# Weight splits moved from GpSimd to VectorE in a two-layer transformer block, with the engine orders laid out anew

## The edit

VectorE instead of GpSimd does the 15 subtractions, with the same operands and waits. All four engine orders are new. In TensorE's, `1turn_x` (which waits for the second input's normalisation) and `0fw_q` now stand ahead of the third and fourth projection of slot 0. The pieces named here stand in the orders like this:

```diff
 ORDER = {
     "PE": """
-        0turn_x 0qk011 0qk000 0qk010 0qk001 1turn_x 0v00 1qk010 1qk001 1qk000 0v01 0turn_qk001 1v00 0fw_q 1fw_q
...
+        0turn_x 0qk000 0qk001 1turn_x 0fw_q 0qk010 0qk011 1qk000 1qk010 1qk001 0v00 1v00 1fw_q 0v01 0turn_qk001
...
     "DVE": """
-        0moments01 0normed0 0hT_high 0sumsq011 1moments01 0sumsq010 1normed0 0sumsq001 1hT_high 0cos000 0sumsq000
...
+        0moments01 0normed0 0hT_high 1moments01 0sumsq000 1normed0 0sumsq001 1hT_high 0unit000 0cos000 0unit001
...
+        1mean000 0moments11 1mean001 0normed1 0split_gate01 0split_qkv2 0split_gate00 0hn_lo0 0split_qkv0 0fw_act
+        1mean011 0product02 1mean010 0product00 0product01 0split_qkv1 0split_gate11 1h2_high00 0x_high 0res 0x_lo
+        1h2_high01 1moments10 0split_gate10 1moments11 0sumsq101 0sumsq110 1normed1 0sumsq100 0cos100 1hn_lo0 0unit101
...
+        0split_up6 0h2_high10 0split_up3 0mean110 1max111 0moments20 0h2_high11 0split_up2 0moments21 0split_up1
+        0normed2 1mean101 1mean100 0hn_lo1 1mean111 0split_up4 0split_up0 0product12 0product10 0product11 1mean110
+        1h2_high10 0split_up5 1moments20 0moments31 1h2_high11 0normed3 1moments21 0split_up7 0y_lo 1normed2 0x1b
...
     "Pool": """
-        0sin001 0sin000 0sin010 0sin011 1sin000 0split_gate11 1sin001 0split_gate10 1sin010 1sin011 0split_gate01
-        0split_qkv1 0split_qkv2 0split_qkv0 0split_gate00 0split_up0 0split_up7 0split_up3 0sin101 0split_up4 0sin100
-        0sin111 0split_up5 0split_up6 0sin110 1sin100 1sin101 0split_up1 0split_up2 0load_w 1sin110 1sin111 0causal0
-        0causal1 0sparse1 1causal0 0sparse0 1causal1 1sparse0 1sparse1""",
+        0sin000 0sin001 0sin010 1sin001 0sin011 1sin000 1sin010 1sin011 0sin101 0sin100 0sin110 0sin111 1sin101 1sin110
+        1sin100 1sin111 0load_w 0causal0 1causal1 0sparse1 0causal1 0sparse0 1causal0 1sparse0 1sparse1""",
 }
...
             def split_weight(hi, lo, weight, name):
-                nc.gpsimd.tensor_tensor(lo, weight, hi.bitcast(F32), ALU.subtract).then_inc(done[name], 1)
+                nc.vector.tensor_tensor(lo, weight, hi.bitcast(F32), ALU.subtract).then_inc(done[name], 1)
             def split_up(s, e):
-                pool.wait_ge(loaded["m_w1"], 16)
-                pool.wait_ge(loaded["m_w1_hi"], 16)
+                dve.wait_ge(loaded["m_w1"], 16)
+                dve.wait_ge(loaded["m_w1_hi"], 16)
                 split_weight(m_w1_hi[:, e], m_w1_lo[:, e], m_w1[:, e], "split_up")
...
```

More of the change, by code:

```diff
@@ L49 @@
     "PE": """
-        0turn_x 0qk011 0qk000 0qk010 0qk001 1turn_x 0v00 1qk010 1qk001 1qk000 0v01 0turn_qk001 1v00 0fw_q 1fw_q
[L51 to L68, removed]
-    "DVE": """
-        0moments01 0normed0 0hT_high 0sumsq011 1moments01 0sumsq010 1normed0 0sumsq001 1hT_high 0cos000 0sumsq000
[L71 to L84, removed]
@@ L85 @@
-    "Activation": """
[L86 to L101, removed]
@@ new lines @@
+        0turn_x 0qk000 0qk001 1turn_x 0fw_q 0qk010 0qk011 1qk000 1qk010 1qk001 0v00 1v00 1fw_q 0v01 0turn_qk001
+        0turn_qk000 0sim000 0sim001 0turn_qk010 0turn_qk011 0turn_p001 1turn_qk001 1v01 0turn_p000 1qk011 0pv001
+        0sim011 1turn_qk000 0pv000 1sim001 0sim010 0turn_p011 0turn_o000 0turn_o001 1sim000 0wo00 1turn_qk010
+        1turn_qk011 0turn_p010 0pv011 0pv010 1sim010 0fw_turn 1turn_p001 1sim011 0turn_h00 0turn_o010 0turn_o011
+        1turn_p000 0wo01 1pv000 1pv001 0turn_h01 1turn_p011 1turn_p010 1turn_o000 0fw_up 1turn_o001 0turn_hn0 1fw_turn
@@ new lines @@
+        1wo00 1pv011 1pv010 0gate_hi02 0gate02 0gate_hi00 0gate00 0gate_hi01 0gate01 1turn_o011 0down02 1turn_o010
+        0down00 0down01 0fw_down 1wo01 1turn_h00 0qk101 1turn_h01 0qk110 0qk100 0qk111 0v10 1turn_hn0 1fw_up 1gate_hi02
+        1gate02 0v11 1gate_hi00 1gate00 1gate_hi01 1gate01 0turn_qk101 1down02 1down00 1down01 1fw_down 0turn_qk100
+        1qk110 1qk101 1qk100 0turn_qk110 1qk111 0sim100 0sim101 0turn_qk111 1v10 0sim111 1v11 0sim110 0turn_p100
+        0turn_p101 1turn_qk101 0pv101 0pv100 1turn_qk110 0turn_o101 1turn_qk100 0turn_p111 1sim101 1sim100 0pv111
@@ new lines @@
+        1turn_qk111 0turn_o100 0turn_p110 1sim110 0wo10 1sim111 0pv110 0turn_h10 0turn_o111 1turn_p100 0turn_o110 0wo11
+        1turn_p110 0turn_h11 1turn_p101 1turn_p111 1pv100 1pv101 1pv110 1pv111 0turn_hn1 1turn_o101 1turn_o100
+        0gate_hi10 0gate_hi12 0gate12 0gate10 0gate_hi11 0gate11 1wo10 0down12 0down10 0down11 1turn_o111 1turn_h10
+        0xtok 1turn_o110 1wo11 1turn_h11 0turn_y 0project 1turn_hn1 0scores0 0scores1 1gate_hi10 1gate10 1gate_hi11
+        1gate_hi12 1gate12 1gate11 0up00 0up01 1down12 1down10 1down11 1xtok 0up11 0out0 0turn_comb 0up10 1turn_y 0up21
@@ new lines @@
+        1project 0expert_bias 0up31 0up20 1scores1 1scores0 0up30 0out1 1turn_comb 1up00 1expert_bias 1up01 1up10 0out2
+        0up40 1up20 1up11 1out0 0up41 1up21 0out3 1out1 0up50 1up31 1up30 1out2 0turn_w0 0up51 0turn_w1 1up40 0attend
+        0up60 1up41 0attend_out 1out3 1up51 0out4 0up61 1up50 1up61 1turn_w0 0up71 1turn_w1 0out5 1attend 0up70
+        1attend_out 0out6 1out4 1up60 1out5 1up71 1up70 1out6 0out7 1out7""",
+    "DVE": """
+        0moments01 0normed0 0hT_high 1moments01 0sumsq000 1normed0 0sumsq001 1hT_high 0unit000 0cos000 0unit001
+        0sumsq010 0sumsq011 0unit010 0cos001 1sumsq001 0cos010 0unit011 1unit001 0cos011 0max001 0max000 1cos001
+        0fw_norm 1sumsq010 1sumsq000 1cos000 0mean001 1sumsq011 1unit010 0max011 0mean000 1unit011 1cos010 0max010
+        1cos011 1unit000 1max001 0fw_unit 1max000 0h2_high00 0mean010 0mean011 1max010 1max011 0moments10 0h2_high01
+        1mean000 0moments11 1mean001 0normed1 0split_gate01 0split_qkv2 0split_gate00 0hn_lo0 0split_qkv0 0fw_act
+        1mean011 0product02 1mean010 0product00 0product01 0split_qkv1 0split_gate11 1h2_high00 0x_high 0res 0x_lo
+        1h2_high01 1moments10 0split_gate10 1moments11 0sumsq101 0sumsq110 1normed1 0sumsq100 0cos100 1hn_lo0 0unit101
+        1fw_act 0cos101 1product02 0sumsq111 1product00 1product01 0unit110 1x_high 1x_lo 0unit111 0cos110 1res
+        1sumsq101 0cos111 1sumsq110 1cos100 0unit100 0max100 1unit110 0max101 1unit101 1cos101 0max111 1sumsq100
+        1cos110 0mean101 1sumsq111 0mean100 1unit111 0max110 1cos111 1unit100 1max101 1max100 0mean111 1max110
+        0split_up6 0h2_high10 0split_up3 0mean110 1max111 0moments20 0h2_high11 0split_up2 0moments21 0split_up1
+        0normed2 1mean101 1mean100 0hn_lo1 1mean111 0split_up4 0split_up0 0product12 0product10 0product11 1mean110
+        1h2_high10 0split_up5 1moments20 0moments31 1h2_high11 0normed3 1moments21 0split_up7 0y_lo 1normed2 0x1b
+        0values 0compress 0route 1hn_lo1 0top0 0top1 1product12 1product10 1product11 0top2 0combine 1moments31 1x1b
+        1normed3 0top3 0top4 1y_lo 1values 0acc 1compress 1route 0add0 1combine 1top0 0add1 0top5 0top6 0top7 1top1
+        1top2 1top3 1acc 0add2 0top8 1add0 1top4 0mix1 1add1 0mix0 1top5 1top6 1top7 1add2 1top8 0att 0add3 1mix0 0add4
+        1mix1 0add5 1att 1add3 0add6 1add4 1add5 1add6 0add7 1add7""",
@@ new lines @@
+    "Activation": """
+        0root0 0hT_low 0xT 0squares000 0raw_q0 1root0 0inv_norm000 0squares001 1hT_low 1xT 0inv_norm001 0squares010
+        1squares000 0squares011 1raw_q0 0inv_norm010 0v_out00 1squares001 1squares010 0fw_sq 1fw_sq 0v_out01
+        0inv_norm011 1inv_norm001 0qkT001 0qkT000 1v_out00 0exp001 0exp000 1qkT001 0qkT010 1v_out01 0pT001 0qkT011
+        0pT000 1squares011 1inv_norm010 1qkT000 1inv_norm011 1inv_norm000 0exp011 0oT000 0oT001 0exp010 0pT011 0fw_root
+        1qkT010 0pT010 0h2_low00 1qkT011 1exp001 0fw_qT 1exp000 0oT011 0oT010 1pT000 1pT001 0h2_low01 1exp011 1exp010
+        0root1 1oT000 1pT011 1pT010 1oT001 0x_hn0 0gelu0 1h2_low00 1oT011 1oT010 0x_low 1fw_qT 1h2_low01 0xT_sum0
+        0squares101 0squares110 1root1 0raw_q1 0squares100 0inv_norm101 0squares111 0inv_norm110 1x_hn0 0v_out10 1gelu0
+        0v_out11 1x_low 0inv_norm111 0qkT100 1xT_sum0 1squares101 0inv_norm100 1squares110 1raw_q1 0qkT101 1squares111
+        1inv_norm101 1squares100 1inv_norm110 0qkT110 0qkT111 1v_out10 0exp100 0exp101 1v_out11 0pT101 0pT100 1qkT101
+        0exp111 1inv_norm111 1qkT100 0pT111 0oT101 1inv_norm100 0exp110 1qkT110 1qkT111 0oT100 1exp101 0pT110 0h2_low10
+        1exp100 1exp110 0oT111 0oT110 1pT100 0h2_low11 1exp111 1pT110 1pT101 0root2 1pT111 0x_hn1 1oT100 1oT101 0gelu1
+        1h2_low10 0xT_sum1 1oT111 1oT110 0root3 1h2_low11 0yT 1root2 0qk_tokens 1x_hn1 0raw0 0raw1 0route_exp 1gelu1
+        0relu01 1xT_sum1 0relu00 1root3 0relu11 1yT 0relu21 0relu10 0combT 1qk_tokens 0relu20 1route_exp 1raw0 1raw1
+        1combT 0relu30 1relu00 1relu10 1relu01 0relu40 0relu31 1relu11 1relu20 0relu41 0soft1 1relu21 0soft0 1relu31
+        1relu30 0wT0 0relu50 0wT1 1relu40 0atT 0relu51 1relu41 1soft0 1relu51 1soft1 0relu61 0relu60 1wT0 1wT1 1atT
+        1relu50 1relu60 1relu61 0relu71 0relu70 1relu71 1relu70""",
@@ L120 @@
```

(35 more changed lines are left out.)

## The computation

```python
x = L0_attn_hidden_states
xn = _layernorm(x, axis=-1)
x = x + _L0_attn_ref(xn, ...) + _L0_ffn_ref(xn, ...)   # _L0_ffn_ref: 2 depth steps, as below
xn = _layernorm(x, axis=-1)
x = x + _L1_attn_ref(xn, ...) + _L1_ffn_ref(xn, ...)
# one depth step of _L0_ffn_ref
h = shift_token(x); q, k, v = split(h @ wqkv)
q = l2norm(q) * qs; k = l2norm(k) * ksc; q, k = rotary_xpos(q, k)
x = x + local_attention(q, k, v) @ wo
h = layernorm(shift_token(x)) @ w1 + b1
a, g = split(h); x = x + (a * gelu(g)) @ w2 + b2
# _L1_ffn_ref
h = relu(einsum('td,ehd->teh', xf, w1) + b1)
expert_out = einsum('teh,edh->ted', h, w2) + b2
out = einsum('ted,te->td', expert_out, combine)        # combine: weights of the top 2 experts
```

## Where the time went without the edit

| | before |
|---|---|
| median of 3 runs | 226.75 us (226.54 to 228.16) |
| the profiled execution, its own time | 226.78 us |
| its span in the profile | 224.9 us |
| TensorE busy | 205.3 us (91%) |
| VectorE busy | 172.4 us (77%) |
| ScalarE busy | 127.9 us (57%) |
| GpSimd busy | 59.3 us (26%) |
| granted TensorE clock (share of full), cores 0 to 3 and cores 4 to 7 | 0.851 to 0.855, 0.983 to 0.992 |
| spans of these two groups of cores | 221.9 to 224.9 us, 211.4 to 214.5 us |

### Its profile

The page is one execution under the profiler, slowest core; times in us unless marked ns, Lnnn a source line. Parts: engine busy times, 40 slices in busy tenths (PEclk is TensorE's granted clock), DMA queues, the critical chain, the costliest instruction groups (busy, mean ns, idle before and its releaser), DMA issues.

```text
span 224.9 us, 4482 instructions; the slowest of 8 cores (211.4 to 224.9 us)
## 1 busy us (share of the span) xinstructions
PE 205.3 (91%) x1540; PEld 173.5 (77%) x1540; DVE 172.4 (77%) x532; ACT 127.9 (57%) x331; POOL 59.3 (26%) x66
## 2 busy tenths in 40 slices
PE   4867979999996999997999999979999998999994
PEld 4523748687884867786779788759999998999994
DVE  3499996689977489899999667689789799965322
ACT  3285534775554475875682858438636684657250
POOL 0637552048051006175642000001000720070000
PEclk9988886888887788888888888877888999999999
DMA  6999951000900000111136000000000000000001
GB/s 152 297 256 327 360 177 27 0 3 9 358 9 3 0 1 0 25 27 24 25 117 259 3 1 3 0 0 0 3 0 1 3 0 1 4 0 3 0 0 50
DMA packets 5541, 14.22 MB, mean 63 GB/s; under 512 B 477, under 2 KB 3343, under 8 KB 5135
## 3 DMA queue, kind: packets, MB, share of 16 engines
q1 hardware_dynamic: 4655, 7.66, 11.4%
q0 software_dynamic: 576, 5.68, 7.2%
q10 hardware_dynamic: 288, 0.59, 1.1%
HBM read 12.60 MB, written 0.26 MB: 57 GB/s over the span
## 4 chain that ended last, share of the span: by engine, by line
PE 53%; DVE 34%; issue 7%; ACT 2%; DMA 1%; POOL 1%; DVEq 0%; POOLq 0%; ACTq 0%
PE ps L958 43%; PE ps L961 6%; DVE bufC L649 5%; PE ps L965 4%; DVE bufB L649 4%; DVE qk_n L759 4%; DVE ssq L670 2%; DVE newt L649 2%; DVE bufB L654 2%; DVE newt L668 2%; DVE ssq L787 2%; DVE top L654 1%; DMA ident<-in_ident 1%; DVE qk_n L760 1%; DVE fast L894 1%
## 5 line engine op out<-in xcount | busy, mean ns | idle before, releaser
L401 POOL TENSOR_TENSOR bufA<-bufB,tab_sin 128x512 f32<-128x512 f32 x16 | 22.6, 1418 | 52.2 <-DVE bufB L649 48.5
L602 ACT ACTIVATE qkT<-ps,small 128x256 f32<-128x256 f32 x64 | 25.5, 476 | 12.8 <-PE ps L958 12.7
L958 PE MATMUL ps<-m_w,qkT 128*128 128x128 f32 x256 | 31.7, 281 | 0.1
L958 PEld LDWEIGHTS ps<-m_w,qkT 128*128 128x128 f32 x256 | 30.2, 196 | 0.7 <-DVE fast L894 0.5
L958 PEld LDWEIGHTS ps<-qkT 64*64 64x64 f32 (+1 forms) x192 | 17.1, 174 | 6.2 <-issue 5.8
L958 PE MATMUL ps<-qkT 64*64 64x128 f32 (+1 forms) x192 | 21.0, 312 | 0.0
L958 PE MATMUL ps<-x_hi,m_w_hi 128*128 128x256 f32 x64 | 20.7, 323 | 0.0
L961 PE MATMUL ps<-ident,bufB 128*128 128x128 f32 x104 | 17.8, 307 | 1.4 <-DVE bufB L945 0.9
L958 PE MATMUL ps<-x_hi,m_w_lo 128*128 128x256 f32 x64 | 18.3, 286 | 0.0
L958 PE MATMUL ps<-x_lo,m_w_hi 128*128 128x256 f32 x64 | 18.3, 286 | 0.0
L894 DVE SCALAR_TENSOR_TENSOR fast<-ps,comb,fast 128x128 f32<-128x128 f32 x32 | 9.5, 345 | 10.7 <-PE ps L958 10.5
(11 more groups left out here) (202 smaller groups left out, 499.4 us busy)
## 6 DMA issues: line engine op xcount, KB each, us to landing
m_w_hi<-in_m_w POOLq DMA_DIRECT2D x1, 2048.0 KB, 18.2
m_w<-in_m_w SPq DMA_DIRECT2D x1, 2048.0 KB, 9.3
m_w<-in_m_w POOLq DMA_DIRECT2D x1, 2048.0 KB, 9.4
vmix<-v SPq DMA_DIRECT2D x8, 130.0 KB, 2.2
wqkv<-in_wqkv SPq DMA_DIRECT2D x3, 256.0 KB, 6.6
m_w<-in_wqkv SPq DMA_DIRECT2D x1, 768.0 KB, 22.1
wqkv_hi<-in_wqkv POOLq DMA_DIRECT2D x1, 768.0 KB, 12.3
m_w<-in_w SPq DMA_DIRECT2D x1, 684.0 KB, 13.5
```

What stands on the lines that cost most here:

```text
L401: nc.gpsimd.tensor_tensor(bufA[:, j, hs].rearrange("p h (a n) -> p h a n", a=2), halves[:, :, ::-1], tab, ALU.mult).then_inc(done["sin"], 1)
L602: last = nc.scalar.activation(hbuf[:, s, e % 2, 2 * t + i, :], ps[s][:, 1 - t, S * i:S * (i + 1)], ACT.Relu, bias=m_b1[:, e, 2 * t + i:2 * ...
L958: return nc.tensor.matmul(out, a, b, start=start, stop=stop, skip_group_check=shared)
```

## A guess before measuring

No single engine bounds: to about 105 us a chain of waits between TensorE and VectorE, later a nearly full TensorE. 226.75 less 4.2 us of stall plus 1.6 us for splits gave 224.15, predicted as 224.2 us, range 220.5 to 228.3.

## On the chip

Change in run time: -8.9%.

The changed kernel takes 207.88 us as the median of 10 runs, against 228.46 us before, measured 10 times beside it; the ratio is 0.911, with a 95% interval of 0.905 to 0.916. The prediction was 224.2 us, with 220.5 to 228.3 us as its range.

The account below looks back on a forecast made before the run.

Parts of the forecast that it names:

- The early wait of TensorE for the second input: At the early projections: waiting after two projections instead of four was taken as free, since VectorE sets the pace there.
- That TensorE is nearly full after about 105 us: Later part of the kernel: TensorE nearly full, 14.85 of 15 us at 120 to 135 us.
- The stall of VectorE behind splits, 4.2 us on the chain: Four tiny VectorE operations, from 66.29 and 97.22 us on, stretched beside GpSimd's weight splits; 4.2 us of stall goes away.
- 1.6 us for the splits' own time on VectorE: Charge of 0.8 us between first layer's norm and gate products, and 0.8 us around the second norm.
- The later pair of stretched operations, from 97.22 us on: Two VectorE operations of 128x8 on the chain, taking 1.16 and 1.21 us, counted as stall behind splits.
- The 9.5 us of work forecast for VectorE: VectorE gets 11 subtractions of 512 columns and four of 342, 9.5 us, mostly where it has room.
- with their stalls: The sixteen rotary products stay on GpSimd and their stalls stay too; no saving was counted.
- The other side: Splits delay norms and softmax, first projections slip 1 to 2 us, late expert weights: 229 us; slower by over 1%: 0.18.

## Looking back

### Why the time fell by 20.6 us, and where the prediction was wrong

The main cause of the measured outcome is TensorE's granted clock: the change moved two early projections of TensorE behind a wait, and with that most executions lost the cores that ran at 0.81 of full clock for 140 us and more. Before, every recorded execution (33 of 33) had at least one pair of cores with a mean clock near 0.85; in the trace such a core falls to 0.81 of full at 12.5 to 13.1 us and stays there, but for drops to 0.50 of 3.4 us, until 172 or 173 us. After, 8 of 14 executions had none. With the early wait for the second input alone put back behind four projections, the changed kernel took 223.3 us instead of 207.9 us, with low cores in 7 of 7 executions. The second cause is VectorE's stalls beside GpSimd, which the change took from 16.3 to 3.9 us on a full-clock core; such cores went from 214.7 to 204.1 us, and that this came from the stalls is argued from the traces, since only the moved splits were run by themselves (212.9 us).

Point by point:

- **The early wait of TensorE for the second input, now after two projections instead of four, was taken to be free.** This is the step that failed, and it is worth 15.4 us (223.3 us with the late wait put back, 207.9 us without). The argument looked only at waits: VectorE sets the pace there, so TensorE may do two projections more or less ahead of its wait. That is true of the waits: full-clock cores took 203.5 us with the late wait and 204.1 us with the early one. But the dense projections that TensorE does by about 13 us decide whether its clock falls there for some 160 us. Two real projections put into the idle gap brought the low cores back (223.2 us, 6 of 6 executions); identity products of about the same length in the same gap did not (0 of 8; the 214.4 us come from pairs that fell only later, at about 138 us in the trace). With four warm-up products instead of ten they went away with the late wait (211.7 us, 0 of 6), and in the otherwise old kernel (220.9 us, 0 of 6, against 228.2 us).
- **Why fewer warm-up products help.** They are identity products too, which by themselves did not bring the fall; but with four of them TensorE ran at half pace for much of the four early projections, 5.1 to 6.7 us for them instead of 3.67. Over the six traced executions with four projections at this place, a pair of neighbouring cores fell to 0.81 at 12.4 to 14.4 us exactly where both had passed them in 3.67 to 3.70 us (11 pairs), and kept its clock there where one or both took 5.1 us or more (13 pairs), before's own cores 4 to 7 among them. So what counts is that both cores of a pair do these projections at full pace. This is read from the traces and fits all 24 pairs; no run changed the pace alone.
- **The clock stood in the rows and was left out.** The spans before showed 0.85 on four cores and 0.99 on four, 221.9 to 224.9 us against 211.4 to 214.5 us. The prediction took a slow core's trace for the kernel and priced nothing that could change which cores are slow. A row of spans by core that differ by 10 us with the same program is a term of the sum.
- **That TensorE is nearly full after about 105 us held in full for the low clock only.** On a low-clock core before it was busy for 15.00 of 15 us at 105 to 120 us; on a full-clock core for 12.38 us, with VectorE at 14.38 us, and only at 120 to 135 us nearly full again (14.30). With the clock up VectorE's work weighs more: full-clock cores gained 10.6 us (214.7 to 204.1), low-clock ones 3.7 us (224.3 to 220.6).
- **The stall of VectorE behind splits, 4.2 us on the chain, was about right as a mechanism and size.** With the splits alone moved, low cores went from 224.4 to 220.6 us, 3.8 us, and full-clock ones by about 2 us. The forecast of these cores' gain was 4.2 less 1.6 us for the splits' own time on VectorE, 2.6 us; the charge was not measured by itself, and is not needed to explain 3.8 us. The later pair of stretched operations, from 97.22 us on, does lie beside splits in the trace, two of them from 96.54 us on for 3.04 us. The 9.5 us of work forecast for VectorE measured 9.6 us.
- **That the sixteen rotary products stay on GpSimd "with their stalls" was wrong in its second half.** They stayed, and of 10.8 us of stalls beside them 2.7 us were left (full-clock cores). The new orders mostly set a VectorE operation that reads PSUM, or one that starts just ahead, beside a rotary product. The cosine products went from 914 to 689 ns, and TensorE's wait for them from 10.3 to 0.4 us. Such stalls depend on what runs beside what, so a new order can remove them without moving work. With the splits alone moved and the old orders kept, the cosine products still took 915 ns and the time was 224.4 us. At low clock this gain does not show: such cores took 220.6 us with the splits alone moved, and 220.6 us with the whole change.
- **The other side did not come.** A loss through splits that queue ahead of norms, or through expert weights that load late, did not show: the splits alone saved time, and the last expert weights, whose load starts at 129.0 us on a full-clock core and lands 8.1 us later, appear in no long wait of TensorE.

What the parts are worth depends on the clock and on each other. From before, the program parts bring 228.4 to 223.3 us while the clock stays low, and the clock then 15.4 us; or fewer warm-up products bring 228.2 to 220.9 us in the old program, and the program parts then 13 us. With the new orders but the splits in two blocks on GpSimd, cores took 214.6 us at clocks of 0.94 to 0.97: TensorE starved behind the stalls, and its clock fell to 0.50 twice for 6.8 us.

The Trainium skill, "TensorE: Matmul & The Clock Gate", section "Part 1: The HAM clock gate", tells of a current limiter that takes a die to 13/16 of the 2.4 GHz clock when three or more of its cores run dense products, and that operands of all zeros or ones do not trip it. 13/16 is 0.8125, and the traces show 0.81, between the two levels of 1.2 and 2.4 GHz. The identity products, mostly zeros, left the clock up at 13 us while real projections did not, which goes the same way. But here cores fell in neighbouring pairs (0 and 1, 2 and 3, 4 and 5, 6 and 7), in 2, 4, 6 or 8 at a time, and not by die: in the profiled execution cores 6 and 7 had 0.86, and cores 4 and 5 of the same die 1.00 and 0.99. That it is a current limit was not measured; that real early projections bring it and identity products do not, was.

What stays open: why 6 of 14 executions of the changed kernel still have a low pair (in the traced one it fell only at 18.2 to 18.4 us, while another pair with the same early work kept its clock); what brings the later drop to 0.81 (at about 138 us in the traced execution) that left 18 of 64 cores at a mean of 0.93 with the identity fill, and 10 of 48 with the real one; what decides whether TensorE on a core reaches its full pace before its first projections or only in the midst of them (at 12.7 to 13.0 us on two cores of before), which differs between the cores of one execution; and what the splits cost with the new orders at their old, spread-out places on GpSimd.

### What to carry to other kernels

Look at the spans and granted clocks of all cores first: if the same program runs 10 us longer on some, the clock is a term of the sum. Dense TensorE work in the first microseconds is then a candidate to move or to slow down even where it lies in idle time, and so are warm-up products, which let the dense work behind them run at full pace. A GpSimd operation that reads SBUF is best set beside VectorE operations that read PSUM; count the stretch of tiny VectorE operations to see what it costs. Read each stretch at both clocks: a TensorE that was full at 0.77 to 0.81 (15.00 of 15 us) had 2.6 us in 15 to spare at full speed. And read a mean clock with care: 0.81 can be one long stretch at 0.81 or one at 0.50 and one at 1.00.

### What the runs showed of the hardware that I had not expected

- Two projections (1.7 us of TensorE) in an idle gap at about 11 us gave 34 of 48 cores a mean clock of 0.86 or less, 0.81 for most of the way in the trace; eight identity products of about the same length gave that to none of 64.
- The cores of low clock always came in neighbouring pairs, and in the traces with four early projections a pair fell at 12.4 to 14.4 us only where both its cores had passed them at full pace (3.67 to 3.70 us; 11 of 24 pairs).
- Once at 0.81, the clock of before's low cores went back to 1.00 at 172 or 173 us, whatever their end (221.9 to 224.9 us).
- A VectorE operation on 8 elements takes 0.17 us alone and up to 1.2 us beside a GpSimd operation; whichever starts first keeps its time: the cosine product 0.69 us, GpSimd's two products then 3.02 us.
- With four warm-up products ahead, TensorE took 6.00 us for projections that took 3.67 us with ten, at half pace until about 13.2 us, while the clock row said 1.00 in both. The full warm-up gained 2.3 us there and cost 11.6 us in the end (223.3 against 211.7 us). Ten were not always enough: cores 4 and 7 of before took 5.59 and 5.62 us.
